# The down and mix products of eight experts as three f32r terms, with low-rank-in ahead of most of gate and up

### Which function is being tuned?

```python
def _fused_linear(x, W, qa, qb, scale, w):
    out = x @ W.T
    a = jnp.einsum('th,krh->tkr', x, qa)
    b = jnp.einsum('tkr,khr->tkh', a, qb)
    mix = jnp.einsum('tkh,tk->th', b, w)
    return out + scale[None, :] * mix

def expert(muW, gW, gqa, gqb, gs, uW, uqa, uqb, us, dW, dqa, dqb, ds, w):
    xe = x + w @ muW.T
    gate = jax.nn.silu(_fused_linear(xe, gW, gqa, gqb, gs, w))
    up = _fused_linear(xe, uW, uqa, uqb, us, w)
    return _fused_linear(gate * up, dW, dqa, dqb, ds, w)
```

### Which lines change?

`mix` and `down` are made of three f32r products each: high by high, and the two of high by low. ScalarE copies the high parts of the mix weights, the low-rank products, the hidden values and the down weights. GpSimd subtracts to get the low parts of weights and hidden values; VectorE does so for the low-rank products. The down weights are scaled whole (the upper rows of the scale are set to one). `low_in` of unit n+2 goes ahead of two thirds of `base`. The new tiles lie where the shared expert's were. Cut:

```diff
-                    pool.tensor_tensor(DW[j][64:P, 1, :], DW[j][64:P, 1, :], DS[j][64:P, :], ALU.mult).then_inc(scaled, 1)
+                def low_mix(f):
+                    j = f % 2
+                    pool.wait_ge(late_hi, 2 * f + 1)
+                    pool.tensor_tensor(QBlo[j][:], QB[j][:], QBhi[j][:].bitcast(F32), ALU.subtract
+                                       ).then_inc(late_lo, 1)
+                def scale_down(f):
+                    j = f % 2
+                    pool.tensor_tensor(DW[j][:, 1, :], DW[j][:, 1, :], DS[j][:], ALU.mult
+                                       ).then_inc(scaled, 1)
+                def low_down_weights(f):
+                    j = f % 2
+                    pool.wait_ge(late_hi, 2 * f + 2)
+                    pool.tensor_tensor(DWlo[j][:], DW[j][:], DWhi[j][:].bitcast(F32), ALU.subtract
+                                       ).then_inc(late_lo, 1)
+                def low_hidden(n, k):
+                    pool.wait_ge(h_hi[k], n + 1)
+                    pool.tensor_tensor(hlo[:, n % 2, k, :], hh[:, n % 2, k, :], hhi[:, n % 2, k, :].bitcast(F32), ALU.subtract
+                                       ).then_inc(h_lo[k], 1)
...
+                for n in range(UNITS):
+                    f = (n + 3) // NCH
+                    low_hidden(n, 1)
+                    if n % NCH == 1 and f < EXPERTS:
+                        low_w1(f)
+                    if n + 2 < UNITS:
+                        low_hidden(n + 2, 0)
+                    if f < EXPERTS:
+                        if n % NCH == 1:
+                            scale_mix(f)
+                            low_mix(f)
+                            scale_down(f)
+                        elif n % NCH == 2:
+                            low_down_weights(f)
...
                 def mix(n):
                     j = n // NCH % 2
                     if n % NCH == 0:
-                        pe.wait_ge(scaled, 2 * (n // NCH) + 2)
+                        pe.wait_ge(late_lo, 2 * (n // NCH) + 1)
                     pe.wait_ge(aw_done, n + 1)
-                    pe.matmul(out_bank(n, 0), QB[j][0:64, 0:P], aw[0:64, :], start=False, stop=True)
-                    pe.matmul(out_bank(n, 1), QB[j][64:P, 0:P], aw[64:P, :], start=False, stop=True)
-                    pe.matmul(out_bank(n, 2), QB[j][:, P:2 * P], aw[:], start=False, stop=True).then_inc(g_full, 1)
+                    terms = ((QBhi[j][:], awhi[:]), (QBhi[j][:], awlo[:]), (QBlo[j][:], awhi[:]))
+                    for t, (q, a) in enumerate(terms):
+                        for i in range(2):
+                            r = slice(64 * i, 64 * i + 64)
+                            pe.matmul(out_bank(n, i), q[r, 0:P], a[r, :], start=False, stop=(t == 2))
+                    for t, (q, a) in enumerate(terms):
+                        ins = pe.matmul(out_bank(n, 2), q[:, P:2 * P], a, start=False, stop=(t == 2))
+                    ins.then_inc(g_full, 1)
...
                 def down(n, half):
+                    if half == 0:
+                        for k in range(2):
+                            pe.wait_ge(h_lo[k], n + 1)
...
+                    terms = ((high, DWhi[j][:]), (low, DWhi[j][:]), (high, DWlo[j][:]))
                     for i in (2 * half, 2 * half + 1):
-                        for k in range(2):
-                            ins = pe.matmul(bank(OUT_Y)[:, (i % 2) * D:(i % 2 + 1) * D], hh[:, n % 2, k, i * P:(i + 1) * P],
-                                            DW[n // NCH % 2][:, k, :], start=(k == 0), stop=(k == 1))
+                        for t, (h, w) in enumerate(terms):
+                            for k in range(2):
+                                ins = pe.matmul(bank(OUT_Y)[:, (i % 2) * D:(i % 2 + 1) * D], h[:, k, i * P:(i + 1) * P],
+                                                w[:, k, :], start=(t + k == 0), stop=(t + k == 3))
...
                         if (n + 2) % NCH == 0:
                             pe.wait_ge(w1lo_done, (n + 2) // NCH + 1)
-                        base(n + 2)
-                        base_masks(n + 2)
+                        base(n + 2, (0,))
                     pe.wait_ge(dw_done, n + 1)
                     if n + 2 < UNITS:
+                        masks_ready(n + 2)
                         low_in(n + 2)
+                        base(n + 2, (1, 2))
+                        base_masks(n + 2)
                     down(n, 0)
...
+                def high_low_rank(n):
+                    act.wait_ge(aw_raw, n + 1)
+                    act.activation(awhi[:], aw[:], ACT.Copy).then_inc(aw_hi, 1)
+                def high_hidden(n):
+                    act.wait_ge(h_done, 2 * n + 1)
+                    act.activation(hhi[:, n % 2, 0, :], hh[:, n % 2, 0, :], ACT.Copy).then_inc(h_hi[0], 1)
+                def high_rest(n):
+                    act.wait_ge(dw_done, n + 1)
+                    act.activation(hhi[:, n % 2, 1, :], hh[:, n % 2, 1, :], ACT.Copy).then_inc(h_hi[1], 1)
...
                 for n in range(UNITS):
-                    act.wait_ge(g_full, n + 1)
-                    if n >= 2:
-                        act.wait_ge(h_done, 2 * n - 2)
-                    act.activation(sg[:, n % 2, 0, :], bank(3 * (n % 2)), ACT.Silu).then_inc(sg_done, 1)
...
+                    high_rest(n)
+                    if n + 2 < UNITS:
+                        high_low_rank(n + 2)
+                        silu(n + 2)
+                        high_hidden(n + 2)
...
-                    dve.tensor_tensor(aw[:], bank(OUT_A), WB[f % 2][:, cols_of(n)], ALU.mult).then_inc(aw_done, 1)
+                    dve.tensor_tensor(aw[:], bank(OUT_A), WB[f % 2][:, cols_of(n)], ALU.mult).then_inc(aw_raw, 1)
+                    dve.wait_ge(aw_hi, n + 1)
+                    dve.tensor_tensor(awlo[:], aw[:], awhi[:].bitcast(F32), ALU.subtract).then_inc(aw_done, 1)
```

More of the change, by code:

```diff
@@ L1334, in ffn @@
         sg, hh = sb("sg", [P, 2, 2, CH]), sb("hh", [P, 2, 2, CH])
[L1335 to L1339, removed]
         two = lambda n, s, d=F32: [sb(f"{n}_{h}", s, d) for h in range(2)]
@@ L1350, in ffn @@
         invf, pick = sb("invf", [P, 2, E_ALL]), sb("pick", [P, 2, E_ALL])
+        with ExitStack() as shared:
+            ss = lambda n, s, d=F32: shared.enter_context(nc.sbuf_tensor(n, s, d))
+            SHW = ss("SHW", [P, 2, 2 * PADDED])
+            shh = [ss(f"shh_{j}", [P, SH_N, CH]) for j in range(2)]
+            sh_sg = ss("sh_sg", [P, 2, CH])
+            SHhi, SHlo = ss("SHhi", [P, 2, 2 * PADDED], F32R), ss("SHlo", [P, 2, 2 * PADDED], F32R)
+            SHD = ss("SHD", [P, SH_N, D])
+        QBhi, QBlo = [[sb(f"QB{h}_{j}", [P, 2 * P], F32R) for j in range(2)] for h in ("hi", "lo")]
+        hhi, awhi, awlo = sb("hhi", [P, 2, 2, CH], F32R), sb("awhi", [P, CH], F32R), sb("awlo", [P, CH], F32R)
+        hlo = sb("hlo", [P, 2, 2, CH], F32R)
+        DWhi, DWlo = [[sb(f"DW{h}_{j}", [P, 2, D], F32R) for j in range(2)] for h in ("hi", "lo")]
         xn = [t[:].rearrange("p (t d) -> p t d", d=D) for t in WB]
@@ L1369, in ffn @@
         sh_full, sh_act, sh_h, sh_y, sh_added = sem("sh_full"), sem("sh_act"), sem("sh_h"), sem("sh_y"), sem("sh_added")
-        w1hi_done, w1lo_done, scaled = sem("w1hi_done"), sem("w1lo_done"), sem("scaled")
+        w1hi_done, w1lo_done = sem("w1hi_done"), sem("w1lo_done")
+        scaled, late_hi, late_lo = sem("scaled"), sem("late_hi"), sem("late_lo")
+        aw_raw, aw_hi, aw_done = sem("aw_raw"), sem("aw_hi"), sem("aw_done")
+        h_hi, h_lo = [[sem(f"{n}{k}") for k in range(2)] for n in ("h_hi", "h_lo")]
         wm_full, wm_read, wm_done = sem("wm_full"), sem("wm_read"), sem("wm_done")
-        a_full, aw_done, g_full = sem("a_full"), sem("aw_done"), sem("g_full")
+        a_full, g_full = sem("a_full"), sem("g_full")
         sg_done, h_done = sem("sg_done"), sem("h_done")
@@ L1442, in _ @@
                     load_w1(f)
-                    sp.wait_ge(a_full, (f - 1) * NCH)
+                    sp.wait_ge(g_full, (f - 1) * NCH)
                     load_masks(f, slice(0, TOK), wt_in[f % 2])
@@ L1482, in low_w1 @@
                     if f >= 2:
-                        pool.wait_ge(a_full, (f - 1) * NCH)
+                        pool.wait_ge(g_full, (f - 1) * NCH)
                     pool.wait_ge(w1hi_done, f + 1)
@@ L1486, in low_w1, with scale_mix @@
                                        ).then_inc(w1lo_done, 1)
-                def scale(f):
+                def scale_mix(f):
                     j = f % 2
@@ L1491, in scale @@
                     pool.tensor_tensor(QB[j][:], QB[j][:], QS[j][:], ALU.mult).then_inc(scaled, 1)
-                    pool.wait_ge(scaled, 2 * f + 1)
-                    pool.tensor_tensor(DW[j][64:P, 1, :], DW[j][64:P, 1, :], DS[j][64:P, :], ALU.mult).then_inc(scaled, 1)
-                    pool.wait_ge(scaled, 2 * f + 2)
+                def low_mix(f):
[16 more added lines that the diff above has]
+                                       ).then_inc(h_lo[k], 1)
```

(78 more changed lines are left out.)

### Where does the old version spend its time?

How to read it: one execution, slowest core, us unless ns; L and a number is a source line. 1 busy time by engine, 2 the same in 40 slices (tenths; PEclk the granted TensorE clock), 3 DMA queues, 4 the chain that set the end, 5 groups by cost and what they waited for, 6 DMA issues and landing times.

```text
span 1036.2 us, 13171 instructions
## 1 busy us (share of the span) xinstructions
PE 898.9 (87%) x5229; PEld 581.5 (56%) x5260; DVE 565.5 (55%) x1257; ACT 317.4 (31%) x546; POOL 128.0 (12%) x113
## 2 busy tenths in 40 slices
PE   1447989897989897877398999999999999999996
PEld 1224655555555554553277756666666666666664
DVE  1267676868685868661796225353535343535333
ACT  0114656565656565653144010000000000000000
POOL 1031111202030202000551000010101010101000
PEclk9968999999999999996699999999999999999999
DMA  4300000000000000000401501212112030403001
GB/s 155 102 25 26 2 26 1 27 1 26 2 27 1 2 1 1 2 1 1 129 1 34 128 12 34 62 38 46 54 32 68 8 92 1 99 1 66 1 21 61
DMA packets 20059, 36.62 MB, mean 35 GB/s; under 512 B 3560, under 2 KB 14056, under 8 KB 18968
## 3 DMA queue, kind: packets, MB, share of 16 engines
q1 hardware_dynamic: 19848, 34.67, 12.8%
q10 hardware_dynamic: 144, 1.05, 0.3%
HBM read 32.30 MB, written 3.41 MB: 34 GB/s over the span
## 4 chain that ended last, share of the span: by engine, by line
PE 39%; DVE 10%; issue 2%; ACT 0%; DVEq 0%
PE psum L1617 11%; PE psum L1659 10%; PE psum L1608 3%; PE psum L1640 3%; PE psum L1642 3%; PE psum L1648 2%; DVE mu_w L1908 2%; PE psum L1590 2%; PE psum L1633 1%; PE psum L1575 1%; PE psum L1600 1%; DVE xhi L1828 1%; DVE x L1945 1%; DVE hh L1934 1%; PE psum L1609 1%
## 5 line engine op out<-in xcount | busy, mean ns | idle before, releaser
L1077 ACT ACTIVATE s_PT<-psum 128x1024 f32<-128x1024 f32 x128 | 131.5, 1027 | 98.5 <-PE psum L923 97.0
L1795 ACT ACTIVATE sg<-psum 128x512 f32<-128x512 f32 x32 | 19.1, 597 | 396.0 <-PE psum L1642 396.0
L1659 PE MATMUL psum<-DW,hh 128*128 128x256 f32 x512 | 121.4, 380 | 5.1 <-DVE hh L1934 3.1
L1238 DVE TENSOR_REDUCE s_mx<-psum 128x2 f32<-128x514 f32 x128 | 88.2, 689 | 52.6 <-PE psum L937 52.3
L1945 DVE SCALAR_TENSOR_TENSOR x<-psum,sums,x 128x256 f32<-128x256 f32 x128 | 56.0, 479 | 109.1 <-PE psum L1659 109.1
L1659 PEld LDWEIGHTS psum<-DW,hh 128*128 128x128 f32 x512 | 97.3, 191 | 31.8 <-issue 14.4
L937 PE MATMUL psum<-s_KT,s_QX 49*128 49x512 f32 x256 | 65.9, 512 | 39.7 <-DVE s_mx L1239 39.7
L1239 DVE TENSOR_REDUCE s_mx<-psum 128x2 f32<-128x510 f32 x128 | 86.8, 679 | 0.0
L1013 PE MATMUL psum<-s_PT,s_Vx 128*17 128x256 f32 x1280 | 85.7, 419 | 1.1 <-ACT s_PT L1077 1.1
L1920 DVE TENSOR_TENSOR aw<-psum,WB 128x512 f32<-128x512 f32 x32 | 22.1, 692 | 114.8 <-PE psum L1609 114.5
L992 PE MATMUL psum<-wkv,s_ctxT 128*128 128x512 f32 x160 | 77.8, 620 | 0.3 <-ACT s_Vx L1104 0.3
(11 more groups left out here) (193 smaller groups left out, 1440.2 us busy)
## 6 DMA issues: line engine op xcount, KB each, us to landing
WB<-w_dram SPq DMA_DIRECT2D x14, 512.0 KB
s_ctxT<-in_ctxT SPq DMA_DIRECT2D x8, 640.0 KB, 4.0
W<-in_w1T SPq DMA_DIRECT2D x8, 512.0 KB, 3.6
DW<-in_downT SPq DMA_DIRECT2D x8, 256.0 KB, 9.5
out<-x SPq DMA_DIRECT2D x4, 512.0 KB, 2.9
x<-in_x SPq DMA_DIRECT2D x1, 1792.0 KB, 10.7
wkv<-in_wkvT ACTq DMA_DIRECT2D x1, 1024.0 KB
MU<-in_muP SPq DMA_DIRECT2D x8, 128.0 KB, 4.2
```

The source lines that it names most:

```text
L1077: act.activation(PT[:, u % 8, :, :, :].rearrange("p a k n -> p (a k n)"), pair(1), ACT.Exp).then_inc(s_free, 1)
L1238: dve.tensor_reduce(mx[:, qt, 2 * hp:2 * hp + 2, 0:1], s_[:, :, 0:IMG], AX, ALU.max)
L1659: ins = pe.matmul(bank(OUT_Y)[:, (i % 2) * D:(i % 2 + 1) * D], hh[:, n % 2, k, i * P:(i + 1) * P], DW[n // NCH % 2][:, k, :], start=(k == ...
```

### What were the times without the change?

| | before |
|---|---|
| time, median of 3 runs | 1036.26 us (1034.49 to 1040.11) |
| profiled execution: time, span | 1037.94 us, 1036.2 us |
| TensorE busy | 898.9 us (87%) |
| VectorE, ScalarE, GpSimd busy | 565.5, 317.4, 128.0 us |
| TensorE busy from 680 to 740 us | 59.26 of 60 us |
| VectorE, ScalarE, GpSimd from 680 to 740 us | 29.61, 4.75, 8.67 us |
| granted TensorE clock from 560 us on | 1.00 |

### Faster or slower?

Slower: a run takes 2.8% more time than it did.

The changed kernel took 1065.13 us, median of 4 runs (1061.76 to 1067.37), beside 1035.67 us for the kernel before: the ratio is 1.0284, with a 95% interval of 1.0263 to 1.0304. It is about 29 us slower. Its profiled execution has a span of 1063.6 us.

A forecast was written before the change was run, and what follows sets the result against it. TensorE, busy about 99% of the expert loop, sets the end in program order. 40 us saved against 21 us bank waits, 10 us longer chain, 6 us slower VectorE and 6 us head and tail: +3 us, so 1040 us, range 1016 to 1066.

The forecast's parts named there:

- the saving: Down and mix on TensorE: 3.65 to 2.9 us and 2.02 to near 1.5 us, about 1.25 us per unit, 40 us.
- the price of one product: Down on TensorE: one one-pass product of 256 columns takes about 122 ns, against 228 ns per two-pass float32 record.
- The strongest counter-case: Down on TensorE: short products can't hide 191 ns weight loads, come every 165 ns; time near 1073 us; no chance of its own.
- the wait for the low-rank bank: Low-rank-in on TensorE waits until VectorE has read the low-rank down product's bank: about 0.7 us a unit, 21 us.
- the seven units with the fold: Units whose VectorE also splits folded weights: product, copy and subtraction before the mix cost some 1.4 us more each, 10 us.
- the longer chain to the mix: Product, copy and subtraction before the mix, where VectorE also splits folded weights: some 1.4 us more in seven units, 10 us.
- a VectorE slowed by GpSimd: VectorE: GpSimd's added work slows it, costing about 6 us.
- the head and the tail: First and last units of the expert loop: fewer products for waits to hide behind, about 6 us.

### Why the prediction failed: the saving was short and the waits were long

The forecast was 1040 us, a sum of about zero: 40 us saved by shorter products, 43 us given back in waits. The kernel took 1065 us. A unit is one expert's work on 512 tokens, 32 in all. Low-rank-in makes a unit's low-rank products; VectorE weighs them; the mix is their product with the second low-rank matrix; the fold is the mask weights that VectorE splits once per expert.

**The main cause.** The three-term products are shorter and they did save TensorE time, some 0.9 us in each of 32 units with the new order; the change gave all of it back, and 29 us more, in waits that its own order and its copy-and-subtract chains put before TensorE (44.5 us of waits in place of 9.1), and in half clock behind them. Moving one more third of gate and up in front of the first wait, taking the fold's later steps out of the mix's way, and making the mix of the first two and the down of the last two units in float32 brought the same products to 1009.2 us, 26 us below the kernel before (1035.3 us beside it).

**Right: the price of one product.** It was put at 122 ns for 256 columns and came every 119 ns. The strongest counter-case, weight loads that show and 165 ns a product, gave 1073 us, but that the measured time lies near it is no support for it: the products did not slow down.

**Mis-sized: the saving.** 1.25 us a unit was forecast for the down and the mix. They fell from 5.66 to 4.93 us, 0.73 us. The sum took about half the time of a two-pass record for every product and left out what each group of products costs at its start: the first pair of a down half that follows other shapes took 0.43 us, the others 0.24, so that the two halves came to 3.24 us where 2.9 was put, and the mix to 1.69 where 1.5 was put. The new order of gate and up and low-rank-in, which the forecast put at nothing, gave 0.20 us back. With no wait in front, an ordinary unit so fell from 13.17 to 12.24 us, 0.93 us, or 30 us over 32 units, 10 us short of the 40.

**Right in kind and nearly in size: the wait for the low-rank bank.** Low-rank-in must wait until VectorE has read its bank; with only one third of gate and up in front of this wait, TensorE was to wait 0.7 us a unit, 21 us in all. The profile shows 0.57 us of idle time in 29 units, and the period says what it costs in all: 13.12 us with it, 12.24 without, 0.88 us, which is nearly the whole saving of the unit, or 25.5 us in 29 units. Putting two thirds of gate and up in front of this wait, and nothing else, took the kernel from 1065.1 to 1053.0 us.

**Right in kind and in size: the seven units with the fold.** 10 us for the longer chain to the mix (weighting, copy, subtraction) and 6 us for a VectorE slowed by GpSimd were forecast. The mix waited 1.8 us in each of seven, 12.8 us in all, where the kernel before had waited 0.4 us in six of them. In these units the timeline of VectorE of the changed kernel reads:

```profile
684.76 0.93 DVE L1998 CAST W1hi<-W 128x1024 fp32r<-128x1024 f32 x1
685.60 1.51 DVE L2007 CAST part<-mu_w 128x512 bf16<-128x512 f32 x1
687.15 2.77 DVE L2008 SCALAR_TENSOR_TENSOR mu_w<-part,terms,mu_w 128x512 f32<-128x512 bf16 x1
...
691.20 0.69 DVE L2020 TENSOR_TENSOR aw<-psum,WB 128x512 f32<-128x512 f32 x1
692.59 0.69 DVE L2022 TENSOR_TENSOR awlo<-aw,awhi 128x512 fp32r<-128x512 f32 x1 [0.69 <-ACT awhi L1845]
```

The five operations ahead of the weighting took 6.4 us, 0.6 more than before (one cast went from 0.42 to 1.51 us with GpSimd's new subtractions beside it, two others got shorter), and behind the weighting the copy by ScalarE and the second subtraction put another 1.4 us between the weighted products and the mix. So the longer chain is the larger part of the 1.8 us, and GpSimd's influence the smaller. These units are 1.4 us longer against an ordinary one than they were before, 10 us in seven. Behind four of the seven up to 1.5 us of half clock came on top, about 6 us, which was not in the forecast; that the total comes near the 16 us that were forecast is in this part luck. With the fold's second part between two additions, all else the same, the seven waits were gone and the kernel took 1047.1 us.

**The step that failed most: the head and the tail, put at 6 us for fewer products to hide behind; they became 17.6 us longer.** From the first gate-and-up product to the fourth mix the profiled execution took 9.2 us more, from the 32nd mix to the end 8.4 us more. (The 17.6 hold one of the seven waits above, 1.8 us, and the shorter products of these units are already taken off. Adding up the other terms as measured, 29.8 us saved, 25.5 for the bank and 15.4 for the fold with its half clock, against a loss of 30.2 us from the first gate-and-up product on, leaves some 19 us for head and tail.)

In the last two units nothing is left to hide a chain behind: the weighting, ScalarE's copy (0.63 us) and GpSimd's subtraction (1.26 us) come one after the other, and TensorE waited 4.4 and 3.2 us where it had waited 2.2 and 1.0. The waits alone are 4.4 us more. The rest goes with TensorE's clock: granted at 0.58 on the mean over the last 28 us, it makes a down half of 12 products last near 2.6 us in place of 1.5. In the run with two thirds of gate and up first, the tail had the same two waits, 7.5 us, but two of its last four down halves ran at full clock (0.24 us a pair), and from the 32nd mix on it was 3.4 us shorter. With the last two downs in float32 the tail came back from 31.7 to 22.7 us, and with the first two mixes too, in the same run, the kernel took 1057.6 us.

In the head the first two mixes waited 5.9 us in place of 1.7, and the granted clock from 584 to 612 us was 0.84 in place of 1.00. Not all of this is the chain of copy and subtraction: VectorE's first weighting started 1.9 us after low-rank-in had ended, when a transfer landed that stands behind data which GpSimd had prepared 23 us later than before, since it waited 42.1 us with its subtraction for the first mix weights in front of them. That order was not tested by itself, and in the best kernel, too, the first weighting waits for the transfer. The forecast counted neither the three links in series, nor the clock, nor this order on GpSimd.

The three single edits (two thirds first, the fold's second part between the additions, the ends in float32) took off 12, 18 and 8 us, 38 together; the three at once, 56. A part of the difference is that a wait that goes makes TensorE arrive earlier at the next one: with two thirds of gate and up first, the waits at the mix grew from 18.7 to 25.5 us, and the unit behind each of the seven waits with a fold was longer than others by 1.3 us or more, which in the changed kernel came after four of them only. The rest was not taken apart.

A clock that falls in a stretch of waits is also what the Trainium skill describes in "TensorE: Matmul & The Clock Gate", section "What's actually happening": the gate passes pulses by how busy the engine has lately been. The trace agrees: 0.58 in the tail with its waits, 1.00 from 612 to 980 us in the kernel without a gap.

### What carries over to other kernels?

A split into high and low parts shortens the products of the limiting engine, but it lengthens every chain that feeds them by a copy and a subtraction on other engines; before it is made, go through each wait of the limiting engine and ask what work stands in front of it, and price the first and last units apart, where nothing does. Look as well at what stands behind a new wait in the program of the engine that makes the parts: here a subtraction on GpSimd held up a transfer that another engine needed. A saving per unit is read from the period of an ordinary unit with no wait in it, not from a product's rate times its count. Where work is moved in front of a wait, look one wait further: one of the edits here split the fold in two to free the mix, with the second part one unit later, and it only moved the wait to the masks and cost 13 us.

### What did the runs show of the hardware that I had not expected?

- A one-pass product of 256 columns with a weight load of its own each came every 0.119 us, though a load is recorded with 204 ns; a float32 product of this size took two records of 228 ns, 3.8 times as long. Three terms in place of one float32 product are therefore a small gain here, about a fifth, and less with the start of each group: the two down halves fell from 3.64 to 3.24 us.
- One VectorE operation of 128x512 (the fold's first subtraction) took 2.77 us beside GpSimd's subtraction of 2.58 us and 0.74 us away from it, between two additions. The Trainium skill, "SBUF — State Buffer", section "Terms", says that the two engines share a pair of ports which one holds for a whole instruction; the trace agrees in that VectorE's operation, begun at 687.15, ended at 689.92, after GpSimd's, which ran from 686.79 to 689.37.
- A wait of 1.81 us at 691.5 us was followed by a down half at half clock, 0.43 us a pair; one of 1.82 us at 748.8 us was not, and the pairs after it took 0.24 us. So the same wait cost up to 1.5 us more in some experts than in others; why is not shown.
